# Second experts: output product from float16 pairs instead of fp32, output bias added by tile

### What does this kernel compute?

```python
x = x + _L1_ffn_ref(_layernorm(x), centroid, Wg, bg, W1, b1, W2, b2)

# inside:
w, sel = jax.lax.top_k(dist, 2)
w = softmax(w)
we = zeros((T, 8)).at[arange(T)[:, None], sel].add(w)
for e in range(8):
    h = silu(xs @ Wg[e] + bg[e]) * (xs @ W1[e] + b1[e])     # T x 684
    out = out + we[:, e:e+1] * (h @ W2[e] + b2[e])          # T x 256
```

### What was edited?

W2 is brought into float16 high and low halves as Wg and W1 are: its maxima are taken in the first experts (pieces of 456 instead of 304 columns), with those of bg and b1; attention splits 48 pieces instead of 32; five scales are made instead of two. The gated values are split as they leave PSUM, ScalarE making the high and VectorE the low half. The output product is 18 float16 passes of 256 columns. The output bias comes by DMA for each tile, broadcast over 128 rows, and VectorE adds it in fp32; ScalarE then multiplies by the token's weight.

```diff
@@ experts0
-AC = 304
-NAC = 2 * E * C * F1 // (P * AC)
+AC = 456
+NAC = 3 * E * C * F1 // (P * AC)
+                dve.memset(k.amax[:, NAC:NAC + NBC], 0.0).then_inc(cleared, 1)
+                dve.wait_ge(cleared, 1)
+                dve.wait_ge(rows_in, 16 * NBC)
+                dve.tensor_reduce(k.amax[0:BP, NAC:NAC + NBC], rows[:, :, :], AX.X, ALU.max, apply_absolute_value=True)
@@ attention
-    SPLIT, SR = (8, 14, 18, 24), 3
+    SPLIT, SR = (7, 9, 14, 16, 21, 23), 3
-    pieces = [(e, n, kk) for e in range(E) for n in range(2) for kk in range(KC)]
+    pieces = [(e, n, m) for e in range(E) for n in range(3) for m in range(2)]
@@ load_experts
-        sp.dma_start(k.w2b[0:HP, e, :, :],
-                     a["L1_ffn_W2"][e, :, :].rearrange("(n p) c -> p n c", p=HP)).then_inc(k.w_in[e], 16)
-        sp.dma_start(k.w2b[HP:HP + 1, e, HK - 1, :], a["L1_ffn_b2"][e:e + 1, :]).then_inc(k.w_in[e], 16)
+        sp.dma_start(k.w2h[:, e, :, :, :].rearrange("p h n c -> p h (n c)"), k.w2_d[e, :, :, :]).then_inc(k.w_in[e], 16)
@@ experts1, sync
+                        sp.dma_start(b2[:, r, :], a["L1_ffn_b2"][ds(e, 1), :].rearrange("a c -> (a c)").partition_broadcast(
+                            P)).then_inc(b2_in[r], 16)
@@ experts1, tensor
-                        st.again(pe, y_done, t)
-                        for g in range(HK):
-                            if g % HB == 0:
-                                pe.wait_ge((hl_out, hr_out)[g // HB], t + 1)
-                            rows = HP + (g == HK - 1)
-                            mm = pe.matmul(psY[:, 0:C], hT[0:rows, j, g, :],
-                                           k.w2b[0:rows, ds(e, 1), g, :].rearrange("p a c -> p (a c)"),
-                                           start=(g == 0), stop=(g == HK - 1))
+                        st.again(pe, y_added, t)
+                        pe.wait_ge(hl_out, t + 1)
+                        pe.wait_ge(hr_out, t + 1)
+                        for at, (g, x, w) in enumerate(y_parts):
+                            mm = pe.matmul(psY[:, 0:C], hT[:, j, x, g, :],
+                                           k.w2h[:, ds(e, 1), w, g, :].rearrange("p a c -> p (a c)"),
+                                           start=(at == 0), stop=(at == len(y_parts) - 1))
@@ experts1, scalar
-                        act.wait_ge(h_turned, t * 2 + 2)
-                        act.activation(hT[0:HP, j, HB:HK, :],
-                                       psG[0:HP, 1, 0:HB * P].rearrange("p (k c) -> p k c", k=HB),
-                                       ACT.Copy).then_inc(hr_out, 1)
+                        for n, high in enumerate((hl_high, hr_high)):
+                            act.wait_ge(h_turned, t * 2 + n + 1)
+                            act.activation(hT[:, j, 0, n * HB:(n + 1) * HB, :],
+                                           psG[0:HP, n, 0:HB * P].rearrange("p (k c) -> p k c", k=HB),
+                                           ACT.Copy, scale=k.w_scale[0:HP, 3:4]).then_inc(high, 1)
+                    if st.on(3):
+                        t, j = st.tile(3), st.slot(3, 2)
+                        act.wait_ge(y_added, t + 1)
+                        act.activation(y[:, j, :], y[:, j, :], ACT.Copy, scale=k.wgt[:, ds(t, 1)]).then_inc(y_done, 1)
@@ experts1, vector
-                        dve.tensor_copy(hT[0:HP, j, 0:HB, :],
-                                        psG[0:HP, 0, 0:HB * P].rearrange("p (k c) -> p k c", k=HB)).then_inc(hl_out, 1)
+                        for n, (high, out) in enumerate(((hl_high, hl_out), (hr_high, hr_out))):
+                            dve.wait_ge(high, t + 1)
+                            dve.scalar_tensor_tensor(hT[:, j, 1, n * HB:(n + 1) * HB, :],
+                                                     psG[0:HP, n, 0:HB * P].rearrange("p (k c) -> p k c", k=HB),
+                                                     k.w_scale[0:HP, 3:4], hT[:, j, 0, n * HB:(n + 1) * HB, :], ALU.mult,
+                                                     ALU.subtract).then_inc(out, 1)
-                        dve.tensor_scalar(y[:, j, :], psY[:, 0:C], k.wgt[:, ds(t, 1)], None,
-                                          ALU.mult).then_inc(y_done, 1)
+                        dve.wait_ge(b2_in[j], st.lap(3, 2) * 16 + 16)
+                        dve.scalar_tensor_tensor(y[:, j, :], psY[:, 0:C], k.w_scale[:, 4:5], b2[:, j, :], ALU.mult,
+                                                 ALU.add).then_inc(y_added, 1)
```

More of the change, by code:

```diff
@@ L46 @@
 WTOP = 16384.0
-AC = 304
-NAC = 2 * E * C * F1 // (P * AC)
+HTOP = 2048.0
+AC = 456
+NAC = 3 * E * C * F1 // (P * AC)
+NBC = 2
 ds = bass.ds
@@ L1013, in experts0 @@
         piece_in, piece_seen = s.sems("piecein", AR), s.sem("pieceseen")
+        BP = 96
+        rows = s.sb("biasrows", [BP, NBC, E * F1 // BP])
+        rows_in, cleared = s.sem("rowsin"), s.sem("cleared")
         assert NAC == NTILE + 1
@@ L1022, in _ @@
                 sp.dma_start(k.cent_raw[:, :], k.cent_src).then_inc(k.w1_in, 16)
+                for n, b in enumerate(k.b_src):
+                    sp.dma_start(rows[:, n, :], b.rearrange("e f -> (e f)").rearrange("(p n) -> p n", p=BP)).then_inc(rows_in, 16)
                 for n in range(NAC):
@@ L1026, in _ @@
                         sp.wait_ge(piece_seen, n - AR + 1)
-                    m = n % (NAC // 2)
-                    sp.dma_start(piece[:, n % AR, :], flat[n // (NAC // 2)][:, m * AC:(m + 1) * AC]).then_inc(
+                    m = n % (NAC // 3)
+                    sp.dma_start(piece[:, n % AR, :], flat[n // (NAC // 3)][:, m * AC:(m + 1) * AC]).then_inc(
                         piece_in[n % AR], 16)
@@ L1186, in combine_and_log_map @@
         psW, psC, psA = s.ps("psW", [P, 4, KC * C]), s.ps("psC", [P, BANK]), s.ps("psA", [P, 2, BANK])
-        top, most, two = s.sb("topmost", [P, 1]), s.sb("most", [1, 1]), s.sb("two", [1, 2])
+        top, most, inv = s.sb("topmost", [P, 3]), s.sb("most", [1, 3]), s.sb("inv", [1, 3])
+        five = s.sb("five", [1, 5])
         topped, spread, scales_made = s.sem("topped"), s.sem("spread"), s.sem("scalesmade")
@@ L1204, in _ @@
                 pe.wait_ge(topped, 1)
-                pe.transpose(psA[0:1, 0, 0:P], top[:, :], k.ident[:, :]).then_inc(spread, 1)
+                for n in range(3):
+                    mm = pe.transpose(psA[0:1, 0, n * P:(n + 1) * P], top[:, n:n + 1], k.ident[:, :])
+                mm.then_inc(spread, 1)
                 pe.wait_ge(scales_made, 1)
-                pe.matmul(psA[:, 1, 0:2], k.ones[0:1, :], two[:, :], start=True, stop=True).then_inc(spread, 1)
+                pe.matmul(psA[:, 1, 0:5], k.ones[0:1, :], five[:, :], start=True, stop=True).then_inc(spread, 1)
             @block.vector
@@ L1211, in _ @@
                 ser = Serial(dve, chain)
-                dve.tensor_reduce(top[:, :], k.amax[:, :], AX.X, ALU.max).then_inc(topped, 1)
+                for n, (a0, a1) in enumerate(((0, NAC // 3 * 2), (NAC // 3 * 2, NAC), (NAC, NAC + NBC))):
+                    ins = dve.tensor_reduce(top[:, n:n + 1], k.amax[:, a0:a1], AX.X, ALU.max)
+                ins.then_inc(topped, 1)
                 dve.wait_ge(spread, 1)
-                ser(dve.tensor_reduce(most[:, :], psA[0:1, 0, 0:P], AX.X, ALU.max))
@@ L1215, in _, with powers @@
[L1215 to L1220, removed]
+                def powers(ap):
+                    return dve.tensor_scalar(ap.bitcast(I32), ap.bitcast(I32), 0x7F800000, None, ALU.bitwise_and)
@@ new lines, in _ @@
+                ser(dve.tensor_reduce(most[:, :], psA[0:1, 0, 0:3 * P].rearrange("p (n c) -> p n c", n=3), AX.X, ALU.max))
+                ser(dve.tensor_scalar(most[:, :], most[:, :], 2.0 ** -40, None, ALU.max))
+                ser(powers(most[:, :]))
+                ser(dve.scalar_tensor_tensor(most[:, 2:3], most[:, 0:1], float(C), most[:, 2:3], ALU.mult, ALU.add))
+                ser(powers(most[:, 2:3]))
+                ser(dve.reciprocal(inv[:, :], most[:, :]))
+                dve.tensor_scalar(five[:, 0:1], inv[:, 0:1], WTOP, None, ALU.mult)
@@ new lines, in _ @@
+                dve.tensor_scalar(five[:, 1:2], most[:, 0:1], 1.0 / (WTOP * XS), None, ALU.mult)
+                dve.tensor_scalar(five[:, 2:3], inv[:, 1:2], WTOP, None, ALU.mult)
+                dve.scalar_tensor_tensor(five[:, 3:4], inv[:, 2:3], HTOP, inv[:, 2:3], ALU.mult, ALU.mult)
+                ser(dve.scalar_tensor_tensor(most[:, 2:3], most[:, 2:3], 1.0 / (WTOP * HTOP), most[:, 2:3], ALU.mult, ALU.mult))
+                ser(dve.tensor_tensor(five[:, 4:5], most[:, 2:3], most[:, 1:2], ALU.mult))
@@ L1221, in _ @@
                 dve.sem_inc(scales_made, 1)
                 dve.wait_ge(spread, 2)
-                ser(dve.tensor_copy(k.w_scale[:, :], psA[:, 1, 0:2]))
+                ser(dve.tensor_copy(k.w_scale[:, :], psA[:, 1, 0:5]))
                 def group(ap, g):
@@ L1527, in attention @@
     TURN = ST - 4
-    SPLIT, SR = (8, 14, 18, 24), 3
```

(94 more changed lines are left out.)

### Where does the old version spend its time?

How to read it: one execution, slowest core, us unless ns; L and a number is a source line. 1 busy time by engine, 2 the same in 40 slices (tenths; PEclk the granted TensorE clock), 3 DMA queues, 4 the chain that set the end, 5 groups by cost and what they waited for, 6 DMA issues and landing times. The chain is left out here.

```text
span 2447.1 us, 41930 instructions
## 1 busy us (share of the span) xinstructions
PE 2122.2 (87%) x12901; PEld 1002.7 (41%) x12902; DVE 1312.0 (54%) x2891; ACT 1466.0 (60%) x2353; POOL 410.3 (17%) x662
## 2 busy tenths in 40 slices
PE   5996799942987999999999999999924899999992
PEld 4785455521651222222222222222513567776672
DVE  5567433356885444444445555541287566666664
ACT  2215333324766999999999999999743222222220
POOL 0030466641000000000000000000000333333320
PEclk8998899975997999999999999999957899999996
DMA  5001344452100000000011111111435444444445
GB/s 191 1 1 70 99 123 123 121 177 89 35 16 1 1 1 1 1 1 1 1 48 47 47 48 48 47 48 43 142 112 161 138 141 136 138 139 140 141 134 219
DMA packets 123890, 193.94 MB, mean 79 GB/s; under 512 B 12536, under 2 KB 94192, under 8 KB 123760
## 3 DMA queue, kind: packets, MB, share of 16 engines
q1 hardware_dynamic: 108976, 150.81, 20.4%
q0 software_dynamic: 13632, 37.24, 4.7%
q10 hardware_dynamic: 1152, 4.19, 0.4%
HBM read 141.28 MB, written 46.60 MB: 77 GB/s over the span
## 5 line engine op out<-in xcount | busy, mean ns | idle before, releaser
L1753 ACT ACTIVATE at_pexp<-at_psS 128x1024 f32<-128x1024 f32 x1024 | 964.2, 1023 | 43.3 <-PE at_psS L1659 40.3
L1767 DVE TENSOR_REDUCE at_mx<-at_psM 128x1 f32<-128x512 f32 x474 | 327.5, 691 | 477.7 <-PE at_psM L1686 477.7
L1673 PE MATMUL at_psO<-at_pexp,at_vst 128*32 128x512 f32 x4096 | 546.8, 606 | 0.1
L1659 PE MATMUL at_psS<-l1c_QT,l1c_KT 64*128 64x512 f16 x2048 | 403.6, 387 | 14.4 <-issue 5.6
L1659 PEld LDWEIGHTS at_psS<-l1c_QT,l1c_KT 64*128 64x128 f16 x2048 | 99.4, 92 | 632.8 <-ACT at_pexp L1753 599.4
L2082 PE MATMUL ex_psH<-wide_wgu,ex_xT 128*128 x1278 | 260.1, 357 | 0.2 <-issue 0.2
L2127 ACT ACTIVATE ex_sg<-ex_bias 128x228 f32<-128x228 f32 x213 | 83.7, 393 | 214.2 <-DVE ex_bias L2154 214.2
L2106 PE MATMUL ex_psY<-wide_w2b,ex_hT 114*128 (+1 forms) x852 | 196.0, 379 | 0.7 <-DVE ex_y L2179 0.7
L986 POOL DMA_INDIRECT expert_rows<-ex_y,ex_odx x142 | 140.4, 989 | 318.7 <-issue 226.7
L2154 DVE SCALAR_TENSOR_TENSOR ex_bias<-ex_psH,top_w_scale,ex_bias 128x456 f32<-128x456 f32 x213 | 147.5, 692 | 77.6 <-PE ex_psH L2082 66.8
L1686 PE MATMUL at_psM<-at_ksumT,l1c_QT 64*128 64x512 bf16 x474 | 179.1, 378 | 0.6
(11 more groups left out here) (356 smaller groups left out, 2606.9 us busy)
## 6 DMA issues: line engine op xcount, KB each, us to landing
ex_bias<-in_L_ffn_bg SPq DMA_DIRECT2D x71, 342.0 KB
ex_bias<-in_L_ffn_b SPq DMA_DIRECT2D x71, 342.0 KB
halves<-l1c_KT SPq DMA_DIRECT2D x32, 342.0 KB
wide_wgu<-halves SPq DMA_DIRECT2D x8, 1368.0 KB
normed<-rt_area SPq DMA_DIRECT2D x16, 512.0 KB, 2.6
lm_y<-expert_rows SPq DMA_DIRECT2D x16, 512.0 KB
cb_y<-expert_rows SPq DMA_DIRECT2D x16, 512.0 KB, 9.6
l_w<-in_L_ffn_w SPq DMA_DIRECT2D x24, 256.0 KB
```

The source lines that it names most:

```text
L1659: mm = pe.matmul(psS[:, n, hh * BANK:(hh + 1) * BANK], keys(k.KT, p)[r, kt * P:(kt + 1) * P], keys(k.QT, p)[r, c * BANK:(c + 1) * BANK], s ...
L1673: mm = pe.matmul(psO[g * VW:(g + 1) * VW, y, :], vst[:, p % 2, hh, kt, :], pexp[:, (p * ST + step) % 3 * 2 + n, hh * BANK:(hh + 1) * BANK] ...
L1753: act.activation(pexp[:, u % 6, :], psS[:, u % 2, :], ACT.Exp, scale=D ** -0.5 / (QS * QS)).then_inc(raised, 1)
L1767: dve.tensor_reduce(mx[:, n:n + 1], psM[:, :], AX.X, ALU.max).then_inc(reduced, 1)
```

### How fast was the old version?

| | us |
|---|---|
| time, median of 3 runs | 2449.55 (2449.16 to 2452.89) |
| the profiled execution, its own time | 2448.91 |
| span of its trace | 2447.1 |
| PE busy | 2122.2 (87%) |
| ACT busy | 1466.0 (60%) |
| DVE busy | 1312.0 (54%) |
| POOL busy | 410.3 (17%) |

### What was predicted before the run?

The prediction took TensorE to bound the second experts, where the change mainly acts. From 2449.5 us it took off 47 for the output product and added 4 for costs elsewhere, giving 2407 us, range 2398 to 2424.

### Faster or slower?

Change in run time: -1.5%.

The changed kernel takes 2412.12 us (median of 4 executions, 2408.82 to 2414.36) against 2449.36 us for the kernel before (4 executions). The ratio is 0.985 with a 95% interval of 0.9838 to 0.9862, so 37 us or 1.5% less. The profiled execution took 2414.36 us, the longest of the four; its span is 2412.6 us, 34.5 us shorter than the span of before.

What follows compares the result with a forecast made beforehand.

Steps and rivals of the forecast that it cites:

- What bounds the kernel where the change acts: Second experts, 71 tiles: TensorE sets the pace, busy for all 280.00 us from 2000 to 2280 us, at clock 1.00.
- The size per tile: Output product in the second experts: 1.94 us instead of 2.60, so 0.66 us a tile, 47 us in 71 tiles less.
- The periods of 6.83 and 6.17 us: Second experts: time per tile, 6.83 us before the change from 41 copies in the stretch, 6.17 us after it.
- Weight loads: Output product in the second experts: a float16 weight load of 97 ns just hides behind a pass of 0.108 us.
- VectorE and ScalarE: Second experts: load a tile rises from 4.27 to about 4.9 us and 1.9 to about 2.8, under 6.17 us.
- Attention: Attention: 48 instead of 32 split pieces fit into VectorE's idle time, 1 us at most.
- The prediction's way to a longer time: 48 attention pieces each hold up an exponential of about 1 us, short passes no faster: about 2502 us; slower 0.04.
- What the change costs elsewhere: First experts' larger maxima and wait for bias rows, and longer scale chain: about 3 us together; attention 1 us at most.
- The sum: Whole kernel: 2449.5 - 47 + 4 = 2407 us, range 2398 to 2424; faster 0.94, same 0.02, slower 0.04.

### Why was the prediction right, and where it was off?

**What bounds the kernel where the change acts.** The step was: TensorE is busy for all of the second experts, so only its time counts, and the new work of VectorE and ScalarE hides behind it. It held: in the changed kernel too TensorE was busy for all of the 280 us looked at. The main cause of the measured outcome is that 18 float16 passes of 256 columns hold TensorE for 1.97 us a tile where the 12 fp32 passes held it for 2.60 us, in a stage of 71 tiles that TensorE paces. It is shown from both sides. With the passes alone changed in the kernel before, the time was 2401.45 us against 2447.7 us for before; with the passes alone put back in the changed kernel it was 2454.20 us. The second experts take 436 and 437 us between first and last output product in the two kernels with float16 passes, 481 us in both with fp32 ones. The Trainium skill, FP8 and Floating Point Precision, TensorE Precision Notes, gives true fp32 as four passes through the array, high and low halves in all four products. By that rule the ratio to the three float16 terms is 3/4, an estimate of 1.95 us from 2.60; the measured 1.97 us agrees. The trace shows an fp32 matmul as two records of 0.217 us each, twice a float16 pass of 0.109 us.

**The size per tile.** The step was 18 passes at 0.108 us, from the 0.42 ns a column of the first product, 1.94 us against 2.60 us, so 0.66 us a tile and 47 us in all. The passes took 0.109 us each, 1.97 us in all, and the step from one output product to the next fell from 6.94 to 6.31 us: 0.63 us a tile, 44.7 us in 71 tiles. The stage got shorter by 43.4 us, so this term was too large by 3.6 us. Of these, 2.3 us are the 0.03 us a tile; most of the rest was lost at the stage's end. The last three steps, where TensorE has less other work, shrank by 1.4 us together instead of 1.9, and the last combination's first load came 8.4 us after the last pass's start instead of 8.0. The periods of 6.83 and 6.17 us in the prediction were too short as well: it divided the 280 us by 41 copies, where 280 us hold 40.4 steps of 6.94 us. The sum doesn't use them.

**Weight loads.** The step was that a float16 weight load of 97 ns just hides behind a pass. It held: the new loads take 98 ns, and the passes follow each other at 0.109 us.

**VectorE and ScalarE.** The step was about 4.9 and 2.8 us a tile, under a period of 6.17 us. Measured over 280 us: 222.76 us of VectorE at 6.31 us a tile are 5.0 us, and 129.60 us of ScalarE are 2.9 us. Both stay under the measured period of 6.31 us. The bias tile, 128 KB a tile, raised the DMA share from 0.48 to 0.59, and TensorE did not wait for it. With a third of the output product's passes left out, the period fell on to 5.65 us with VectorE busy for 248.26 of 280 us, and TensorE set the pace still.

**Attention.** The step was that 48 split pieces instead of 32 fit into VectorE's idle time, at most 1 us. From the end of the log map stage (behind the first experts, where expert rows are added to x and the scales are made) to attention's last exponential it is 1151.6 us before and 1151.2 us after, so they cost nothing. The prediction's way to a longer time, each of the 48 pieces holding up one exponential and the weight loads leaving the short passes no faster, did not occur.

**What the change costs elsewhere.** The step was 3 us for the larger maxima, the wait for the bias rows and the longer scale chain, and 1 us in attention. This is the term that was most in error. The first experts took 254.5 and 254.6 us, so the maxima and the bias rows cost nothing that shows. The log map stage alone took 5.1 us more, and this repeats: 63.2 to 64.0 us in the three kernels that have the longer chain as the change left it, 57.6 and 58.1 us in the two with the old one. Three operations of the chain, on one or three elements, were held for 2.00, 2.32 and 1.92 us by the GpSimd adds beside them. With the adds moved behind the chain the same three took 0.16, 0.15 and 0.14 us. The prediction's 3 us named no row, and it did not look at what runs beside the chain. Yet the stage then still took 61.8 us, 3.7 us more than before: the first add to x started 1.8 us later than in the kernel before, and collisions with the adds moved to other operations (four scalar operations on 128 x 256 took 3.40 us instead of 1.38). So the held chain is shown, but not that the whole 5.1 us comes from it. Another 1.1 us came between attention and the second routing: 88.0 to 89.3 us in the four traces with the rest of the change, 86.9 us in the two without it; its cause was not tested. The 2.0 us in the routing are not assigned: this stage took 83.0 to 87.9 us over all kernels, and 85.9 and 83.1 us in two with the same code up to there, so it varies by more than that. In all 8.9 us were taken back in the profiled pair. The timed executions of the changed kernel with the fp32 product put back are 4 to 9 us above those of the kernel before (0.17 to 0.36%); the forecast was 4.

**The sum.** 2407 us were forecast and 2412.12 measured, a gain of 37 us instead of 42. Both terms were off the same way, the gain too large and the cost too small.

### What carries over to other kernels?

Where TensorE is busy for the whole of a stage, count its passes and columns, read the time from start to start, and let the other engines' new work pass as long as each stays under the new period; here VectorE went from 63 to 80% without a cost. A serial chain of tiny operations is not priced by their length: look at what GpSimd runs at the same time. Moving such a collision may only hand it to the next operation, so read the whole stage, not the operation that became quick.

### What did the runs show of the hardware?

A VectorE operation on one element took 2.32 us beside a GpSimd add of 128 x 1024, and 0.15 us without it. Not every form was held: in the kernel before, a scalar multiply on one element took 0.14 us under the same kind of add. Held were a scalar operation on three elements (2.00 us), operations with two tensor inputs on one element (2.32 and 1.92 us), an add to x in the kernel before and in the one with the adds moved behind the chain (3.35 and 3.27 us instead of 1.22), and four scalar operations on 128 x 256 in the changed kernel (3.40 us together instead of 1.38). The Trainium skill, SBUF — State Buffer, Who interferes with whom, has it that a VectorE instruction with two SBUF inputs contends with a GpSimd instruction that reads SBUF, that one in a two-port mode contends with GpSimd too, and that whoever issues first keeps the shared ports for its whole instruction. For the operations with two inputs these traces agree, down to one element; in which mode the held scalar operations ran, no row shows.
